# Two of 27 embedding lookups as one-hot products on TensorE, with the per-sample products in four bursts

## The chip, the cores and the metric

One core of a Trainium2 chip. The metric is device time in microseconds (us) of one execution of the kernel, as a median of several.

## The reference

```python
e = jnp.stack([tbl_f[ids[:, f]] for f in range(27)], axis=1)      # (2048, 27, 128), float32
inter = jnp.einsum('bfd,bgd->bfg', e, e)[:, TRIU_I, TRIU_J]       # 351 pairs of features per sample
h = jnp.concatenate([e.reshape(2048, -1), inter, dense_ctx], axis=1)   # (2048, 3823)
h = jnp.maximum(h @ W_top1 + b_top1, 0.0)                         # 512 wide
h = jnp.maximum(h @ W_top2 + b_top2, 0.0)                         # 256 wide
y = h @ W_top3                                                    # (2048, 1)
```

The tables have 1,000 to 125,000 rows of 128 numbers; tables 2 and 7 have 1,000 rows.

## The kernel before

The 2048 samples go in 16 tiles of 128. For each tile GpSimd issues 27 indirect DMAs, one for each feature, which fetch 128 rows each; TensorE transposes them in seven chunks of up to four features. Every float32 product of the two layers is taken as three passes of a rounded format: ScalarE writes the high part, VectorE the rest, and TensorE multiplies high by high, high by rest and rest by high. The 27 by 27 products of each sample (`gram`) run on the transposed rows once a tile is complete, all 128 samples in a row, and then go through VectorE and ScalarE to become three more blocks of the first layer. All weights stay in SBUF; the weight pairs are split into high part and rest during the first tile. TensorE's order is fixed by the program: the end of the previous tile is woven into the beginning of the next, and `rows`, from which TensorE transposes, has one buffer per feature, which a gather may overwrite once its chunk is transposed.

Of the kernel before, what the change touches and what calls it, by code (L numbers as in the profile page):

```python
# [21 lines left out]
CHUNK = 4  # L22
CHUNKS = [list(range(f, min(f + CHUNK, FEATURES))) for f in range(0, FEATURES, CHUNK)]
HALF_CHUNK = CHUNK // 2
NQ = len(CHUNKS)

# [14 lines left out]
W_AHEAD = 3  # L41
# [3 lines left out]
def extra_rows():  # L45

    flat = [(FEATURES + 1) * f + k for f in range(RUNS) for k in range(1, DIST + 1)]
    flat += [(FEATURES + 1) * f + DIST + 1 for f in range(HALF)]
    rows = []
    for v in flat:  # L50
        i, j = sorted(divmod(v, FEATURES))
        rows.append(FEATURES * DIM + i * FEATURES - i * (i + 1) // 2 + j - i - 1)
    assert sorted(rows) == list(range(FEATURES * DIM, FEATURES * DIM + PAIRS))
    return rows


class Tile:


    def __init__(self, t, parity):  # L60
        self.t, self.parity = t, parity
# [10 lines left out]
def tile_of(t):  # L72
    return Tile(t, t % 2)
# [9 lines left out]
def build(nc, ids, dense, tables, weights, b2, w3, out):  # L83
    with ExitStack() as ctx:
# [24 lines left out]
        ids_sb = sb("ids_sb", [P, TILES * FEATURES], I32)  # L109
        dense_sb = sb("dense_sb", [P, TILES * DENSE])  # L110
        rows = sb("rows", [P, FEATURES, DIM])
# [3 lines left out]
        emb_lo = [sb(f"emb_lo{b}", [P, CHUNK * P], F32R) for b in range(2)]  # L115

        prod32 = sb("prod32", [P, FEATURES, BLOCK32])
        prod = sb("prod", [P, FEATURES * FEATURES])
        extra = sb("extra", [P, EXTRAS])
        extra_hi = sb("extra_hi", [P, EXTRAS], F32R)  # L120
        extra_lo = sb("extra_lo", [P, EXTRAS], F32R)
        h1 = sb("h1", [P, H1])
        h1T_hi = sb("h1T_hi", [P, H1], F32R)
        h1T_lo = sb("h1T_lo", [P, H1], F32R)
        h2 = sb("h2", [P, H2])
        h2w = sb("h2w", [P, H2])
        y = sb("y", [P, TILES])
        y_rows = sb("y_rows", [TILES, P])
# [9 lines left out]
        ids_loaded = sem("ids_loaded")  # L138
        dense_loaded = sem("dense_loaded")
# [4 lines left out]
        cleared = sem("cleared")  # L144
        w_hi_ready = sem("w_hi_ready")
        w_high_ready = sem("w_high_ready")
# [22 lines left out]
        y_transposed = sem("y_transposed")  # L169
        y_rows_ready = sem("y_rows_ready")  # L170
# [4 lines left out]
        def _(sp):  # L175
            sp.dma_start(ids_sb[:, :], ids[:, :]).then_inc(ids_loaded, 16)
# [11 lines left out]
            sp.wait_ge(y_rows_ready, 1)  # L188
            sp.dma_start(out[:, :], y_rows[:, :]).then_inc(stored, 16)
# [3 lines left out]
        def _(pool):  # L193
# [4 lines left out]
                                    base=0, pattern=[[-1, P]], channel_multiplier=1).then_inc(ident_ready, 1)  # L198

            def step(tile, prev, n):  # L200
# [4 lines left out]
                for q, features in enumerate(CHUNKS):  # L205
# [5 lines left out]
                    for f in features:  # L211
                        nc.gpsimd.indirect_dma_start(  # L212
                            rows[:, f, :], None, tables[f],
                            bass.IndirectOffsetOnAxis(
                                ap=ids_sb[:, tile.t * FEATURES + f:tile.t * FEATURES + f + 1], axis=0),
                        ).then_inc(gathered[q], 16)
# [4 lines left out]
        def _(act):  # L221
            def split_weights(j):
                act.wait_ge(w_loaded[j % W_AHEAD], 16 * (j // W_AHEAD + 1))
                if j >= 1:

                    act.wait_ge(w_lo_ready, 2 * j)
                for k, bank in enumerate((misc, second)):
                    nc.scalar.copy(bank[:, :].bitcast(F32R), w_raw[:, 2 * j + k, :]).then_inc(w_high_ready, 1)  # L228
                nc.scalar.copy(w_hi[:, 2 * j:2 * j + 2, :], w_raw[:, 2 * j:2 * j + 2, :]).then_inc(w_hi_ready, 1)  # L229

# [18 lines left out]
            def extras_hi(prev, n):  # L249
                act.wait_ge(extra_transposed, prev.t + 1)  # L250
                if n >= 2:

                    act.wait_ge(acc_ready, prev.t)
                nc.scalar.copy(extra_hi[:, :], misc[:, :EXTRAS]).then_inc(extra_hi_ready, 1)

            def relu1(prev, n):
# [4 lines left out]
                nc.scalar.activation(h1[:, :], acc[prev.parity][:, :], ACT.Relu).then_inc(h1_ready, 1)  # L261

            def h1_hi(prev, n):
                act.wait_ge(h1_transposed, prev.t + 1)
                if n >= 2:

                    act.wait_ge(second_ready, prev.t)
                nc.scalar.copy(h1T_hi[:, :], misc[:, :]).then_inc(h1T_hi_ready, 1)  # L268

            def step(tile, prev, n):  # L270

                before = {0: compact_products, 1: extras_hi, 2: relu1, 3: h1_hi}
                for q in range(NQ):
                    if n == 0:
                        split_weights(2 * q)
                        split_weights(2 * q + 1)
                    if prev is not None and q in before:
                        before[q](prev, n)
                    if tile is not None:
                        embedding_hi(tile, q, n)  # L280
                if n == 0:
                    for j in range(2 * NQ, W_PAIRS):
                        split_weights(j)

            over_unrolled(act, step)

            act.wait_ge(y_transposed, 1)
            nc.scalar.copy(y_rows[:, :], misc[0:TILES, :P]).then_inc(y_rows_ready, 1)

        @block.vector  # L290
        def _(dve):

            nc.vector.memset(gram[:, :, :], 0.0).then_inc(cleared, 1)
            nc.vector.memset(extra[:, ONE_AT:], 0.0).then_inc(cleared, 1)
            dve.wait_ge(cleared, 2)
            nc.vector.memset(extra[:, ONE_AT:ONE_AT + 1], 1.0).then_inc(cleared, 1)

            def split_weights(j):
                dve.wait_ge(w_hi_ready, j + 1)
                for k, bank in enumerate((misc, second)):  # L300
                    dve.wait_ge(w_high_ready, 2 * j + k + 1)
                    nc.vector.tensor_tensor(w_lo[:, 2 * j + k, :], w_raw[:, 2 * j + k, :], bank[:, :],  # L302
                                            ALU.subtract).then_inc(w_lo_ready, 1)

            def embedding_raw(tile, q, n):
# [4 lines left out]
                if q == 0 and n >= 2:  # L310

                    dve.wait_ge(gram_ready, tile.t - 1)
                f0 = CHUNKS[q][0]
                nc.vector.tensor_copy(  # L314
                    embT_v[tile.parity][:, :, f0:f0 + count],
# [33 lines left out]
            def extras_lo(prev, n):  # L349
                dve.wait_ge(extra_hi_ready, prev.t + 1)  # L350
                nc.vector.tensor_tensor(extra_lo[:, :], misc[:, :EXTRAS], extra_hi[:, :].bitcast(F32),
                                        ALU.subtract).then_inc(extra_lo_ready, 1)

            def h1_lo(prev, n):

                dve.wait_ge(h1T_hi_ready, prev.t + 1)
                nc.vector.tensor_tensor(h1T_lo[:, :], misc[:, :], h1T_hi[:, :].bitcast(F32),  # L357
                                        ALU.subtract).then_inc(h1T_lo_ready, 1)

            def last_layers(prev, n):  # L360
# [6 lines left out]
                nc.vector.tensor_tensor(h2[:, :], second[:, :H2], b2_sb[:, :], ALU.add).then_inc(h2_ready, 1)  # L367
                dve.wait_ge(h2_ready, prev.t + 1)
                nc.vector.scalar_tensor_tensor(out=h2w[:, :], in0=h2[:, :], scalar=0.0, in1=w3_sb[:, :],
# [3 lines left out]
            def step(tile, prev, n):  # L373

                before = {0: [products_by_sample, extras], 1: [extras_lo], 3: [h1_lo], 4: [last_layers]}
                for q in range(NQ):
                    if n == 0:
                        split_weights(2 * q)
                        split_weights(2 * q + 1)
                    if prev is not None:  # L380
                        for work in before.get(q, []):
                            work(prev, n)
                    if tile is not None and q < NQ - 1:
                        embedding_lo(tile, q)
                        embedding_raw(tile, q, n)
                    elif tile is not None:

                        embedding_raw(tile, q, n)
                        embedding_lo(tile, q)
                if n == 0:  # L390
                    for j in range(2 * NQ, W_PAIRS):
                        split_weights(j)
# [4 lines left out]
        def _(pe):  # L397
# [19 lines left out]
            def multiply_rows(tile, q, n, start=0, stop=None):  # L417

                if n == 0:

                    pe.wait_ge(w_lo_ready, 4 * q + 4)
# [4 lines left out]
                for a, f in list(enumerate(CHUNKS[q]))[start:stop]:  # L426
# [4 lines left out]
                if stop is None:  # L431
                    last.then_inc(multiplied, 1)

            def products(prev, n):

                pe.wait_ge(raw_ready, prev.t * NQ + NQ)
                if n == 1:
                    pe.wait_ge(cleared, 1)
                else:

                    pe.wait_ge(prod32_ready, prev.t)
                for s in range(BLOCK32):
                    for c in range(P // BLOCK32):
                        e = embT_v[prev.parity][:, BLOCK32 * c + s, :]
                        last = nc.tensor.matmul(gram[BLOCK32 * c:BLOCK32 * c + FEATURES, s, 0:FEATURES],  # L445
                                                e, e, start=True, stop=True)
                last.then_inc(gram_ready, 1)

            def transpose_extras(prev, n):
                if n == 1:  # L450
                    pe.wait_ge(cleared, 3)

                    pe.wait_ge(w_lo_ready, 2 * W_PAIRS)
                pe.wait_ge(extra_ready, prev.t * 3 + 3)
                if n >= 2:

                    pe.wait_ge(h1T_lo_ready, prev.t)
# [5 lines left out]
            def multiply_extras(prev, n):  # L463
                if n == 1:
                    pe.wait_ge(w_lo_ready, 2 * W1_PAIRS)
# [3 lines left out]
                for x in blocks:  # L469
                    hi_passes(acc[prev.parity][:, :], extra_hi[:, parts[x]], w_hi[:, FEATURES + x, :],  # L470
                              w_lo[:, FEATURES + x, :], False)
                pe.wait_ge(extra_lo_ready, prev.t + 1)
                for x in blocks:
                    last = lo_pass(acc[prev.parity][:, :], extra_lo[:, parts[x]], w_hi[:, FEATURES + x, :],
# [10 lines left out]
            def second_layer(prev, n):  # L485
                if n == 1:
                    pe.wait_ge(w_lo_ready, 2 * W_PAIRS)
                else:

                    pe.wait_ge(h2_ready, prev.t)  # L490
                pe.wait_ge(h1T_hi_ready, prev.t + 1)
# [69 lines left out]
```

## Time and profile before

| | before |
|---|---|
| time, median of 3 (us) | 567.07 (567.06 to 568.83) |
| the profiled execution's own time (us) | 567.68 |
| its span (us) | 565.9 |
| busy: TensorE, GpSimd, VectorE, ScalarE (us) | 493.4, 408.9, 219.9, 134.1 |
| mean granted TensorE clock | 0.979 |
| from one 512-column product to the next, in a run of them, in most of the trace (us) | 0.23 |
| start of the last tile's gram products, in the chain of waits (us) | 547.39 |

Busy time counts instructions that run; an engine that is waiting for a semaphore, or that issues DMAs, is not counted. The chain of waits is followed back from the last instruction: at each step to what released it. "issue" is time in which an engine waited for nothing that the profile shows.

### The profile page before, as it was taken

Reading aid. Unit: us, or ns where it says so; the run is one execution under the profiler, and the core shown is the slowest. Engines: PE = TensorE matmul, PEld = TensorE weight load, DVE = VectorE, ACT = ScalarE, POOL = GpSimd, SP = SyncE. Lnnn points to the kernel's source line nnn. Section 1 sums busy time; section 2 is a strip of 40 time slices with the busy share of each in tenths; the row PEclk is TensorE's granted clock in tenths of the full one; section 3 lists DMA queues with packets and bytes.
Section 4 is the critical chain, followed back from the end, with each engine's and each line's share of the span. In section 5 each row is a group of like instructions: output and inputs, shape, how many; then the busy total and the mean of one; then the engine's idle time right before and its main releaser. Section 6 shows DMA issues by size and latency. Waiting matters only on the chain.

```text
span 565.9 us, 14202 instructions
## 1 busy us (share of the span) xinstructions
PE 493.4 (87%) x6273; PEld 399.0 (71%) x6273; DVE 219.9 (39%) x403; ACT 134.1 (24%) x226; POOL 408.9 (72%) x438
## 2 busy tenths in 40 slices
PE   0764998999999998989998898989889898988976
PEld 0543786878788786878786786867768686776755
DVE  3555542334344343434344333334333343334322
ACT  4666321112121212112121111212112031211111
POOL 5777777777777777777777777777777777777730
PEclk9988998999999998999999899999989999999999
DMA  6667211111111112111111112111112111111110
GB/s 233 182 203 195 69 54 56 52 57 52 53 52 57 54 52 59 52 53 57 53 53 56 54 51 58 53 53 57 52 54 57 53 51 56 54 52 55 56 29 2
DMA packets 18844, 38.24 MB, mean 68 GB/s; under 512 B 7248, under 2 KB 7776, under 8 KB 18784
## 3 DMA queue, kind: packets, MB, share of 16 engines
q0 software_dynamic: 13824, 28.34, 17.5%
q1 hardware_dynamic: 4960, 9.01, 5.2%
q8 instruction: 49, 0.80, 0.6%
q14 instruction: 11, 0.09, 0.1%
HBM read 37.31 MB, written 0.01 MB: 66 GB/s over the span
## 4 chain that ended last, share of the span: by engine, by line
PE 38%; POOL 34%; issue 15%; ACT 5%; DMA 4%; DVE 4%; POOLq 0%; ACTq 0%; DVEq 0%
POOL rows L212 34%; PE acc L411 9%; PE acc L412 8%; PE acc L415 8%; PE gram L445 6%; PE trans L407 4%; DVE w_lo L302 3%; DMA rows<-table,ids_sb 3%; ACT w_hi L229 2%; ACT second L228 1%; ACT misc L228 1%; PE misc L482 1%; PE misc L460 1%; PE second L411 1%; PE second L415 1%
## 5 line engine op out<-in xcount | busy, mean ns | idle before, releaser
L212 POOL DMA_INDIRECT rows<-table,ids_sb x432 | 408.3, 945 | 134.2 <-issue 127.1
L411 PE MATMUL acc<-w_hi,emb_hi 128*128 128x512 f32 x432 | 187.3, 434 | 8.2 <-DVE emb_lo L323 8.2
L412 PE MATMUL acc<-w_lo,emb_hi 128*128 128x512 f32 x432 | 174.1, 403 | 1.0 <-issue 1.0
L415 PE MATMUL acc<-w_hi,emb_lo 128*128 128x512 f32 x432 | 173.5, 402 | 0.0
L323 DVE TENSOR_TENSOR emb_lo<-trans,emb_hi 128x512 fp32r<-128x512 f32 (+1 forms) x112 | 74.9, 669 | 123.5 <-ACT emb_hi L238 122.8
L238 ACT CAST emb_hi<-trans 128x512 fp32r<-128x512 f32 (+1 forms) x112 | 63.9, 570 | 172.3 <-PE trans L407 171.9
L411 PEld LDWEIGHTS acc<-w_hi,emb_hi 128*128 128x128 f32 x432 | 83.6, 193 | 23.2 <-DVE w_lo L302 9.0
L415 PEld LDWEIGHTS acc<-w_hi,emb_lo 128*128 128x128 f32 x432 | 83.3, 193 | 20.4
L412 PEld LDWEIGHTS acc<-w_lo,emb_hi 128*128 128x128 f32 x432 | 84.1, 195 | 14.6 <-issue 1.3
L407 PE MATMUL trans<-ident,rows 128*128 128x128 f32 x432 | 68.0, 279 | 28.5 <-DMA rows<-table,ids_sb 28.5
L314 DVE COPY embT<-trans 128x512 f32<-128x512 f32 (+1 forms) x112 | 74.4, 664 | 30.3 <-ACT emb_hi L238 30.3
L407 PEld LDWEIGHTS trans<-ident,rows 128*128 128x128 f32 x432 | 52.6, 143 | 46.2 <-DMA rows<-table,ids_sb 25.5
L445 PE MATMUL gram<-embT 128*27 128x27 f32 x4096 | 56.4, 197 | 30.0 <-issue 20.9
L445 PEld LDWEIGHTS gram<-embT 128*27 128x27 f32 x4096 | 46.5, 107 | 44.1 <-issue 30.8
L332 DVE STREAM_TRANSPOSE prod<-gram 128x864 f32<-128x864 f32 x16 | 17.3, 1082 | 75.0 <-PE gram L445 69.9
L246 ACT COPY prod<-prod 128x729 f32<-128x729 f32 x16 | 12.9, 804 | 110.0 <-DVE prod L332 110.0
L261 ACT ACTIVATE h<-acc 128x512 f32<-128x512 f32 x16 | 9.6, 597 | 67.1 <-PE acc L415 67.1
L357 DVE TENSOR_TENSOR h1T_lo<-misc,h1T_hi 128x512 fp32r<-128x512 f32 x16 | 11.1, 691 | 32.0 <-ACT h1T_hi L268 32.0
L302 DVE TENSOR_TENSOR w_lo<-w_raw,misc 128x512 fp32r<-128x512 f32 x16 | 11.0, 688 | 29.6 <-ACT w_hi L229 29.6
L367 DVE TENSOR_TENSOR h<-second,b_sb 128x256 f32<-128x256 f32 x16 | 6.8, 424 | 33.5 <-PE second L415 33.5
L412 PE MATMUL acc<-w_lo,extra_hi 128*128 128x512 f32 x48 | 19.0, 396 | 0.0
L411 PE MATMUL acc<-w_hi,extra_hi 128*128 128x512 f32 x48 | 19.0, 396 | 0.0
(39 smaller groups left out, 242.3 us busy)
## 6 DMA issues: line engine op xcount, KB each, us to landing
w_raw<-weights SPq DMA_DIRECT2D x16, 512.0 KB, 3.7
rows<-table,ids_sb POOLq DMA_INDIRECT x432, 2.5
ids_sb<-ids SPq DMA_DIRECT2D x1, 216.0 KB, 2.6
b_sb<-b SPq DMA_DIRECT2D x1, 128.0 KB
w_sb<-w SPq DMA_DIRECT2D x1, 128.0 KB
dense_sb<-dense SPq DMA_DIRECT2D x1, 128.0 KB
out<-y_rows SPq DMA_DIRECT2D x1, 8.0 KB, 1.4
```

The costliest lines, as they stand in the source:

```text
L212: nc.gpsimd.indirect_dma_start(rows[:, f, :], None, tables[f], bass.IndirectOffsetOnAxis(ap=ids_sb[:, tile.t * FEATURES + f:tile.t * FEATU ...
L238: nc.scalar.copy(emb_hi[b][:, :width], trans[b][:, :width]).then_inc(hi_ready, 1)
L246: nc.scalar.copy(prod[:, :].rearrange("p (g f) -> p g f", f=FEATURES), prod32[:, :, 0:FEATURES]).then_inc(prod_ready, 1)
L302: nc.vector.tensor_tensor(w_lo[:, 2 * j + k, :], w_raw[:, 2 * j + k, :], bank[:, :], ALU.subtract).then_inc(w_lo_ready, 1)
L314: nc.vector.tensor_copy(embT_v[tile.parity][:, :, f0:f0 + count], trans[b][:, :count * P].rearrange("d (f s) -> d s f", f=count)).then_inc ...
L323: nc.vector.tensor_tensor(emb_lo[b][:, :width], trans[b][:, :width], emb_hi[b][:, :width].bitcast(F32), ALU.subtract).then_inc(lo_ready, 1)
L332: nc.vector.transpose(prod32[:, :, :], gram[:, :, 0:FEATURES].rearrange("p s g -> p g s")).then_inc(prod32_ready, 1)
L407: last = nc.tensor.transpose(trans[tile.bank(q)][:, a * P:(a + 1) * P], rows[:, f, :], ident[:, :])
L411: nc.tensor.matmul(into, hi, weight_hi, start=first, stop=False)
L412: nc.tensor.matmul(into, hi, weight_lo, start=False, stop=False)
L415: return nc.tensor.matmul(into, lo, weight_hi, start=False, stop=final)
L445: last = nc.tensor.matmul(gram[BLOCK32 * c:BLOCK32 * c + FEATURES, s, 0:FEATURES], e, e, start=True, stop=True)
```

## The change

The rows of tables 2 and 7 are no longer gathered. Both tables are loaded once, split into high part and rest, and kept in SBUF with 125 partitions by 8 blocks. For each pair of tiles VectorE compares the 256 ids of a table with the row numbers of a block, which gives a one-hot matrix, and TensorE multiplies table by one-hot matrix: 32 products of 256 columns for a pair of tiles, which deliver the rows already transposed. The other 25 features are gathered in chunks of 4, 4, 4, 4, 3, 3, 3. The gram products come in four bursts of 32 samples with long products or transposes between them, on one `embT` buffer in place of two. Besides, the weights are split through two pairs of PSUM banks in turn, all their loads are issued without waits, and the result leaves without a transposition. The diff, cut to its core:

```diff
+PICKED = [2, 7]
+GATHERED = [f for f in range(FEATURES) if f not in PICKED]
+ORDER = GATHERED + PICKED
+GATHERS = len(GATHERED)
+SIZES = [4, 4, 4, 4, 3, 3, 3]
+CHUNK = max(SIZES)
+CHUNKS = [list(range(sum(SIZES[:q]), sum(SIZES[:q + 1]))) for q in range(len(SIZES))]
 NQ = len(CHUNKS)
+ROWS = 1000
+ROW_BLOCKS = 8
+K_ROWS = ROWS // ROW_BLOCKS
+HOT_BLOCKS = 2
+TABLE_HOTS = ROW_BLOCKS // HOT_BLOCKS
+HOTS = len(PICKED) * TABLE_HOTS
+PAIR = 2 * P
...
+BURSTS = 4
+TABLE_AFTER = [3, 5]
...
+def weights_in(q):
+    return range(4) if q == 0 else range(2 * q + 2, min(2 * q + 4, W_PAIRS))
+def hots_in(tile, q):
+    if tile.t == 0:
+        return [(0, g) for g in (2 * q - 2, 2 * q - 1) if 0 <= g < HOTS]
+    if tile.parity == 0:
+        return [(tile.pair, NQ - 1 + q)] if q < HOTS - NQ + 1 else []
+    return [(tile.pair + 1, q)] if q < NQ - 1 and tile.t + 1 < TILES else []
+def picks_taken_at(tile):
+    return 5 if tile.t == 0 else 3
...
-        embT = [sb(f"embT{b}", [P, P * FEATURES]) for b in range(2)]
-        embT_v = [e[:, :].rearrange("d (s f) -> d s f", f=FEATURES) for e in embT]
+        rows = sb("rows", [P, GATHERS, DIM])
+        embT = sb("embT", [P, P, FEATURES])
...
-        second = pb("second")
-        w_loaded = [sem(f"w_loaded{s}") for s in range(W_AHEAD)]
+        picks = pb("picks")
+        gram_banks = gram[:, :, :].rearrange("p (b s) g -> p b (s g)", b=2)
+        high = [(misc[:, :], acc[1][:, :]), (gram_banks[:, 0, :], gram_banks[:, 1, :])]
...
+            def load_weights(j):
+                sp.dma_start(w_raw[:, 2 * j:2 * j + 2, :], weights[j].rearrange("p (k n) -> p k n", k=2)
+                             ).then_inc(w_loaded[j], 16)
+            def load_table(k):
+                load_pick_ids(0, k)
+                sp.dma_start(table_raw[k][:, :, :], picked_tables[k].rearrange("(p b) d -> p b d", b=ROW_BLOCKS)
+                             ).then_inc(table_loaded[k], 16)
             sp.dma_start(ids_sb[:, :], ids[:, :]).then_inc(ids_loaded, 16)
             for j in range(W_PAIRS):
-                if j >= W_AHEAD:
-                    sp.wait_ge(w_hi_ready, j - W_AHEAD + 1)
-                sp.dma_start(w_raw[:, 2 * j:2 * j + 2, :], weights[2 * j:2 * j + 2].rearrange("k p n -> p k n")
-                             ).then_inc(w_loaded[j % W_AHEAD], 16)
+                load_weights(j)
+                if j in TABLE_AFTER:
+                    load_table(TABLE_AFTER.index(j))
...
-                act.wait_ge(w_loaded[j % W_AHEAD], 16 * (j // W_AHEAD + 1))
-                if j >= 1:
-                    act.wait_ge(w_lo_ready, 2 * j)
-                for k, bank in enumerate((misc, second)):
-                    nc.scalar.copy(bank[:, :].bitcast(F32R), w_raw[:, 2 * j + k, :]).then_inc(w_high_ready, 1)
+                act.wait_ge(w_loaded[j], 16)
+                if j >= 2:
+                    act.wait_ge(w_lo_ready, 2 * j - 2)
+                for k, bank in enumerate(high[j % 2]):
+                    nc.scalar.copy(bank.bitcast(F32R), w_raw[:, 2 * j + k, :]).then_inc(w_high_ready, 1)
                 nc.scalar.copy(w_hi[:, 2 * j:2 * j + 2, :], w_raw[:, 2 * j:2 * j + 2, :]).then_inc(w_hi_ready, 1)
+            def split_table(k):
+                act.wait_ge(table_loaded[k], 16)
+                nc.scalar.copy(table_hi[k][:, :, :], table_raw[k][:, :, :]).then_inc(table_hi_ready, 1)
+            def pick_halves_hi(pair):
+                act.wait_ge(hot_used, (pair + 1) * HOTS)
+                if pair >= 1:
+                    act.wait_ge(pick_multiplied, 2 * pair)
+                nc.scalar.copy(pick_hi[:, :], picks[:, :]).then_inc(pick_hi_ready, 1)
...
+            def make_hot(pair, g):
+                k, part = divmod(g, TABLE_HOTS)
+                count = pair * HOTS + g
+                if count == 0:
+                    dve.wait_ge(numbered, 1)
+                if part == 0:
+                    dve.wait_ge(pick_ids_loaded[k], 16 * (pair + 1))
+                if count >= 2:
+                    dve.wait_ge(hot_used, count - 1)
+                for b in range(HOT_BLOCKS):
+                    row = part * HOT_BLOCKS + b
+                    nc.vector.tensor_scalar(hot[g % 2][:, b, :], pick_ids_sb[k][:, :], row_number[:, row:row + 1],
+                                            None, ALU.is_equal).then_inc(hot_ready, 1)
+            def pick_halves_lo(pair):
+                dve.wait_ge(pick_hi_ready, pair + 1)
+                nc.vector.tensor_tensor(pick_lo[:, :], picks[:, :], pick_hi[:, :].bitcast(F32),
+                                        ALU.subtract).then_inc(pick_lo_ready, 1)
+            def pick_raw(tile):
+                if tile.parity == 1:
+                    dve.wait_ge(gram_ready, tile.t)
+                nc.vector.tensor_copy(
+                    embT[:, :, GATHERS:FEATURES],
+                    picks[:, :].rearrange("d (f h s) -> d h s f", f=len(PICKED), h=2)[:, tile.parity, :, :]
+                ).then_inc(pick_raw_ready, 1)
...
+            def pick_rows(pair, g):
+                k, part = divmod(g, TABLE_HOTS)
+                if pair == 0:
+                    pe.wait_ge(table_lo_ready, k + 1)
+                elif g == 0:
+                    pe.wait_ge(pick_lo_ready, pair)
+                    pe.wait_ge(pick_raw_ready, 2 * pair)
+                pe.wait_ge(hot_ready, (pair * HOTS + g + 1) * HOT_BLOCKS)
+                into = picks[:, k * PAIR:(k + 1) * PAIR]
+                for b in range(HOT_BLOCKS):
+                    row = part * HOT_BLOCKS + b
+                    nc.tensor.matmul(into, table_hi[k][:, row, :], hot[g % 2][:, b, :], start=row == 0, stop=False)
+                    last = nc.tensor.matmul(into, table_lo[k][:, row, :], hot[g % 2][:, b, :], start=False,
+                                            stop=row == ROW_BLOCKS - 1)
+                last.then_inc(hot_used, 1)
+            def multiply_picks(prev, n):
+                if n == 1:
+                    pe.wait_ge(w_lo_ready, FEATURES)
+                pe.wait_ge(pick_lo_ready, prev.pair + 1)
+                for k in range(len(PICKED)):
+                    part = slice(k * PAIR + prev.parity * P, k * PAIR + (prev.parity + 1) * P)
+                    hi_passes(acc[prev.parity][:, :], pick_hi[:, part], w_hi[:, GATHERS + k, :],
+                              w_lo[:, GATHERS + k, :], False)
+                    last = lo_pass(acc[prev.parity][:, :], pick_lo[:, part], w_hi[:, GATHERS + k, :], False)
+                last.then_inc(pick_multiplied, 1)
...
+            def products(prev, n, burst):
+                if burst == 0:
+                    pe.wait_ge(raw_ready, prev.t * NQ + NQ)
+                    pe.wait_ge(pick_raw_ready, prev.t + 1)
+                    if n == 1:
+                        pe.wait_ge(gram_cleared, 1)
+                    else:
+                        pe.wait_ge(prod32_ready, prev.t)
+                each = BLOCK32 // BURSTS
+                for s in range(burst * each, (burst + 1) * each):
                     for c in range(P // BLOCK32):
-                        e = embT_v[prev.parity][:, BLOCK32 * c + s, :]
+                        e = embT[:, BLOCK32 * c + s, :]
                         last = nc.tensor.matmul(gram[BLOCK32 * c:BLOCK32 * c + FEATURES, s, 0:FEATURES],
                                                 e, e, start=True, stop=True)
-                last.then_inc(gram_ready, 1)
...
-                    products(prev, n)
-                    multiply_rows(prev, NQ - 2, n - 1, start=HALF_CHUNK)
+                if tile is None:
+                    products(prev, n, 0)
+                    products(prev, n, 1)
+                    multiply_rows(prev, NQ - 1, n - 1)
+                    products(prev, n, 2)
+                    products(prev, n, 3)
+                    multiply_picks(prev, n)
+                elif prev is not None:
+                    products(prev, n, 0)
+                    multiply_rows(prev, NQ - 1, n - 1)
+                    products(prev, n, 1)
+                    multiply_picks(prev, n)
+                    products(prev, n, 2)
                 if tile is not None:
                     transpose_rows(tile, 0, n)
-                if prev is not None:
-                    multiply_rows(prev, NQ - 1, n - 1, stop=HALF_CHUNK)
-                    transpose_extras(prev, n)
-                    multiply_rows(prev, NQ - 1, n - 1, start=HALF_CHUNK)
+                if tile is not None and prev is not None:
+                    products(prev, n, 3)
                 if tile is not None:
                     transpose_rows(tile, 1, n)
...
-                after = {0: multiply_extras, 1: transpose_h1, 2: second_layer}
+                after = {0: transpose_extras, 1: multiply_extras, 2: transpose_h1, 4: second_layer}
                 for q in range(NQ - 1):
                     if tile is not None:
-                        multiply_rows(tile, q, n, stop=HALF_CHUNK if q == NQ - 2 else None)
+                        multiply_rows(tile, q, n)
+                        for pair, g in hots_in(tile, q):
+                            pick_rows(pair, g)
...
-            pe.wait_ge(y_ready, TILES)
-            nc.tensor.transpose(misc[0:TILES, :P], y[:, :], ident[:, :]).then_inc(y_transposed, 1)
```

## Rows read from the trace of the kernel before

**Rows 1.** Page, costliest groups: busy, mean ns | idle before, releaser

```profile
L212 POOL DMA_INDIRECT rows<-table,ids_sb x432 | 408.3, 945 | 134.2 <-issue 127.1
```

**Rows 2.** Chain of waits in order of time: start us, us, what

```profile
56.22 0.99 ACT w_hi L229
...
59.71 0.99 ACT w_hi L229
...
154.85 1.17 issue
185.63 1.15 issue
```

**Rows 3.** Timeline of TensorE, one gram stretch: start us, us, what

```profile
315.04 1.86 PE L445 MATMUL gram<-embT 128*27 128x27 f32 x114 [2.01 <-issue]
...
317.42 0.63 PE L412 MATMUL acc<-w_lo,emb_hi 128*128 128x512 f32 x1
317.84 0.51 PE L415 MATMUL acc<-w_hi,emb_lo 128*128 128x512 f32 x1
```

More of the change, by code:

```diff
@@ L21 @@
 TILES = BATCH // P
-CHUNK = 4
-CHUNKS = [list(range(f, min(f + CHUNK, FEATURES))) for f in range(0, FEATURES, CHUNK)]
-HALF_CHUNK = CHUNK // 2
-NQ = len(CHUNKS)
+PICKED = [2, 7]
[5 more added lines that the diff above has]
+CHUNKS = [list(range(sum(SIZES[:q]), sum(SIZES[:q + 1]))) for q in range(len(SIZES))]
+assert sum(SIZES) == GATHERS
+NQ = len(CHUNKS)
+ROWS = 1000
[5 more added lines that the diff above has]
+PAIR = 2 * P
 DIST = (FEATURES - 1) // 2
@@ L40 @@
 W1_PAIRS = K_BLOCKS // 2
-W_AHEAD = 3
+BURSTS = 4
+TABLE_AFTER = [3, 5]
 BLOCK32 = 32
@@ L50, in extra_rows @@
     for v in flat:
-        i, j = sorted(divmod(v, FEATURES))
+        i, j = sorted(ORDER[k] for k in divmod(v, FEATURES))
         rows.append(FEATURES * DIM + i * FEATURES - i * (i + 1) // 2 + j - i - 1)
@@ L57, with __init__ @@
 class Tile:
-    def __init__(self, t, parity):
-        self.t, self.parity = t, parity
+    def __init__(self, t, parity, pair):
+        self.t, self.parity, self.pair = t, parity, pair
     def chunks(self, q):
@@ L80, in over_unrolled, with build @@
     body(None, tile_of(TILES - 1), TILES)
-def build(nc, ids, dense, tables, weights, b2, w3, out):
+def weights_in(q):
[8 more added lines that the diff above has]
+    return 5 if tile.t == 0 else 3
+def build(nc, ids, pick_ids, dense, tables, picked_tables, weights, b2, w3, out):
     with ExitStack() as ctx:
@@ L133, in build @@
         misc = pb("misc")
-        second = pb("second")
-        w_loaded = [sem(f"w_loaded{s}") for s in range(W_AHEAD)]
+        picks = pb("picks")
+        gram_banks = gram[:, :, :].rearrange("p (b s) g -> p b (s g)", b=2)
+        high = [(misc[:, :], acc[1][:, :]), (gram_banks[:, 0, :], gram_banks[:, 1, :])]
+        w_loaded = [sem(f"w_loaded{j}") for j in range(W_PAIRS)]
         small_loaded = sem("small_loaded")
         ids_loaded = sem("ids_loaded")
+        pick_ids_loaded = [sem(f"pick_ids_loaded{k}") for k in range(len(PICKED))]
+        table_loaded = [sem(f"table_loaded{k}") for k in range(len(PICKED))]
+        table_hi_ready = sem("table_hi_ready")
+        table_lo_ready = sem("table_lo_ready")
+        numbered = sem("numbered")
+        hot_ready = sem("hot_ready")
+        hot_used = sem("hot_used")
+        pick_hi_ready = sem("pick_hi_ready")
+        pick_lo_ready = sem("pick_lo_ready")
+        pick_raw_ready = sem("pick_raw_ready")
+        pick_multiplied = sem("pick_multiplied")
         dense_loaded = sem("dense_loaded")
@@ L186, in _ @@
             sp.dma_start(dense_sb[:, :], dense[:, :]).then_inc(dense_loaded, 16)
-            sp.wait_ge(y_rows_ready, 1)
-            sp.dma_start(out[:, :], y_rows[:, :]).then_inc(stored, 16)
+            for pair in range(1, TILES // 2):
+                for k in range(len(PICKED)):
+                    load_pick_ids(pair, k)
+            sp.wait_ge(y_ready, TILES)
+            sp.dma_start(out[:, :], y[:, :]).then_inc(stored, 16)
             sp.wait_ge(stored, 16)
@@ L214, in step @@
                             bass.IndirectOffsetOnAxis(
-                                ap=ids_sb[:, tile.t * FEATURES + f:tile.t * FEATURES + f + 1], axis=0),
+                                ap=ids_sb[:, tile.t * GATHERS + f:tile.t * GATHERS + f + 1], axis=0),
                         ).then_inc(gathered[q], 16)
@@ L260, in relu1 @@
                     act.wait_ge(h1_transposed, prev.t)
-                nc.scalar.activation(h1[:, :], acc[prev.parity][:, :], ACT.Relu).then_inc(h1_ready, 1)
+                nc.scalar.activation(h1, acc[prev.parity][:, :], ACT.Relu).then_inc(h1_ready, 1)
             def h1_hi(prev, n):
                 act.wait_ge(h1_transposed, prev.t + 1)
-                if n >= 2:
-                    act.wait_ge(second_ready, prev.t)
-                nc.scalar.copy(h1T_hi[:, :], misc[:, :]).then_inc(h1T_hi_ready, 1)
+                act.wait_ge(acc_ready, prev.t + 1)
+                nc.scalar.copy(second_hi[:, :], misc[:, :]).then_inc(h1T_hi_ready, 1)
             def step(tile, prev, n):
-                before = {0: compact_products, 1: extras_hi, 2: relu1, 3: h1_hi}
+                before = {1: compact_products, 2: extras_hi, 3: relu1, 4: h1_hi}
                 for q in range(NQ):
                     if n == 0:
-                        split_weights(2 * q)
-                        split_weights(2 * q + 1)
+                        for j in weights_in(q):
+                            split_weights(j)
+                        if 1 <= q <= len(PICKED):
+                            split_table(q - 1)
                     if prev is not None and q in before:
                         before[q](prev, n)
+                    if tile is not None and tile.parity == 0 and q == picks_taken_at(tile):
+                        pick_halves_hi(tile.pair)
                     if tile is not None:
                         embedding_hi(tile, q, n)
-                if n == 0:
-                    for j in range(2 * NQ, W_PAIRS):
-                        split_weights(j)
             over_unrolled(act, step)
-            act.wait_ge(y_transposed, 1)
-            nc.scalar.copy(y_rows[:, :], misc[0:TILES, :P]).then_inc(y_rows_ready, 1)
         @block.vector
         def _(dve):
-            nc.vector.memset(gram[:, :, :], 0.0).then_inc(cleared, 1)
             nc.vector.memset(extra[:, ONE_AT:], 0.0).then_inc(cleared, 1)
-            dve.wait_ge(cleared, 2)
+            dve.wait_ge(cleared, 1)
             nc.vector.memset(extra[:, ONE_AT:ONE_AT + 1], 1.0).then_inc(cleared, 1)
@@ L299, in split_weights, with split_table @@
                 dve.wait_ge(w_hi_ready, j + 1)
-                for k, bank in enumerate((misc, second)):
+                for k, bank in enumerate(high[j % 2]):
                     dve.wait_ge(w_high_ready, 2 * j + k + 1)
-                    nc.vector.tensor_tensor(w_lo[:, 2 * j + k, :], w_raw[:, 2 * j + k, :], bank[:, :],
+                    nc.vector.tensor_tensor(w_lo[:, 2 * j + k, :], w_raw[:, 2 * j + k, :], bank,
                                             ALU.subtract).then_inc(w_lo_ready, 1)
+            def split_table(k):
+                dve.wait_ge(table_hi_ready, k + 1)
+                nc.vector.tensor_tensor(table_lo[k][:, :, :], table_raw[k][:, :, :],
+                                        table_hi[k][:, :, :].bitcast(F32), ALU.subtract).then_inc(table_lo_ready, 1)
+            def make_hot(pair, g):
[22 more added lines that the diff above has]
+                ).then_inc(pick_raw_ready, 1)
             def embedding_raw(tile, q, n):
@@ L309, in embedding_raw @@
                 dve.wait_ge(hi_ready, tile.chunks(q))
-                if q == 0 and n >= 2:
-                    dve.wait_ge(gram_ready, tile.t - 1)
+                if q == 0 and n >= 1:
+                    dve.wait_ge(gram_ready, tile.t)
                 f0 = CHUNKS[q][0]
                 nc.vector.tensor_copy(
-                    embT_v[tile.parity][:, :, f0:f0 + count],
+                    embT[:, :, f0:f0 + count],
                     trans[b][:, :count * P].rearrange("d (f s) -> d s f", f=count)).then_inc(raw_ready, 1)
@@ L373, in step @@
             def step(tile, prev, n):
-                before = {0: [products_by_sample, extras], 1: [extras_lo], 3: [h1_lo], 4: [last_layers]}
+                before = {2: extras_lo, 4: h1_lo, 6: last_layers}
                 for q in range(NQ):
                     if n == 0:
-                        split_weights(2 * q)
-                        split_weights(2 * q + 1)
-                    if prev is not None:
-                        for work in before.get(q, []):
-                            work(prev, n)
+                        for j in weights_in(q):
+                            split_weights(j)
+                        if 1 <= q <= len(PICKED):
+                            split_table(q - 1)
+                    if prev is not None and q in before:
+                        before[q](prev, n)
+                    if tile is not None:
+                        if q > 0:
+                            for pair, g in hots_in(tile, q):
+                                make_hot(pair, g)
+                        if tile.parity == 0 and q == picks_taken_at(tile):
+                            pick_halves_lo(tile.pair)
+                            pick_raw(tile)
+                        if q == NQ - 1:
+                            embedding_raw(tile, q, n)
+                            embedding_lo(tile, q)
+                        else:
+                            embedding_lo(tile, q)
+                    if prev is not None and q == 0:
+                        products_by_sample(prev, n)
@@ L383, in step @@
                     if tile is not None and q < NQ - 1:
-                        embedding_lo(tile, q)
                         embedding_raw(tile, q, n)
[L386 to L392, printed above, removed]
+                    if prev is not None and q == 0:
+                        extras(prev, n)
@@ L394, in _ @@
+                    if n == 0 and q == NQ - 1:
+                        dve.wait_ge(w_lo_ready, W_BLOCKS)
+                        nc.vector.memset(gram[:, :, :], 0.0).then_inc(gram_cleared, 1)
+                    if tile is not None and q == 0:
+                        if tile.parity == 1:
+                            pick_raw(tile)
+                        for pair, g in hots_in(tile, q):
+                            make_hot(pair, g)
             over_unrolled(dve, step)
@@ L415, in lo_pass, with multiply_rows @@
                 return nc.tensor.matmul(into, lo, weight_hi, start=False, stop=final)
-            def multiply_rows(tile, q, n, start=0, stop=None):
+            def pick_rows(pair, g):
[17 more added lines that the diff above has]
+                pe.wait_ge(pick_lo_ready, prev.pair + 1)
+                for k in range(len(PICKED)):
+                    part = slice(k * PAIR + prev.parity * P, k * PAIR + (prev.parity + 1) * P)
[3 more added lines that the diff above has]
+                last.then_inc(pick_multiplied, 1)
+            def multiply_rows(tile, q, n):
                 if n == 0:
-                    pe.wait_ge(w_lo_ready, 4 * q + 4)
+                    pe.wait_ge(w_lo_ready, CHUNKS[q][-1] + 1)
+                elif n == 1 and q == 0:
+                    pe.wait_ge(w_lo_ready, W_BLOCKS)
                 if q == 0 and n >= 2:
@@ L425, in multiply_rows @@
                 pe.wait_ge(lo_ready, tile.chunks(q))
-                for a, f in list(enumerate(CHUNKS[q]))[start:stop]:
+                for a, f in enumerate(CHUNKS[q]):
                     part = slice(a * P, (a + 1) * P)
@@ L517, in step @@
                 for q in range(NQ - 1):
                     if tile is not None:
-                        multiply_rows(tile, q, n, stop=HALF_CHUNK if q == NQ - 2 else None)
+                        multiply_rows(tile, q, n)
+                        for pair, g in hots_in(tile, q):
+                            pick_rows(pair, g)
                     if prev is not None and q in after:
@@ L555 @@
           for name, a in arrays.items()}
-    out = nc.dram_tensor("out", (TILES, P), F32, kind="ExternalOutput").ap()
-    build(nc, ap["ids"], ap["dense"], [ap[f"table{f}"] for f in range(FEATURES)], ap["weights"],
+    out = nc.dram_tensor("out", (P, TILES), F32, kind="ExternalOutput").ap()
+    build(nc, ap["ids"], ap["pick_ids"], ap["dense"], [ap[f"table{f}"] for f in GATHERED],
+          [ap[f"table{f}"] for f in PICKED], ap["weights"],
           ap["b2"], ap["w3"], out)
     r = run_bass_kernel_spmd(nc, [arrays], core_ids=[0])
-    return r.results[0]["out"].reshape(BATCH, 1)
+    return r.results[0]["out"].T.reshape(BATCH, 1)
```

97 lines of the change are left out of this document (51 added, 46 removed).

## The prediction

> Two limits lie close together. In the first third TensorE sets the pace: the gaps inside its gram products recur every 30.8 us, one tile [rows 2]. Later GpSimd does: a gather costs (408.3 + 127.1) / 432 = 1.24 us, 33.5 us for 27 [rows 1]. Before both, the weights are split: one pair every 3.49 us, ScalarE and VectorE in turn, sixteen pairs, to about 62 us [rows 2].
>
> Startup: with two pairs of banks ScalarE need not wait for VectorE, so a pair should cost about 2.1 us of ScalarE plus the first tile's own casts and two table casts. I expect the weights done near 46 us and the tiles some 11 us earlier.
>
> Steady state: 25 gathers take 31.0 us. TensorE loses two transposes (0.2 us) and, if shorter bursts no longer outrun their instructions, the gap of 1 to 2 us with the slow products behind it, which start 0.42 us apart where 0.23 is usual [rows 3]. It gains 32 products of 256 columns for two tiles, 1.9 us a tile at 0.12 us each, and about 0.5 us for entering and leaving three more bursts. That makes 31.5 us, and with small waits for VectorE 31.8, against a mean of 32.7 before. Both limits then nearly coincide. The tail loses the transposed result, about 1.5 us.
>
> Sum: 11 us at the start, 14 tiles of 0.9 us, 1.5 us at the end: 25 us, so 542 us.
>
> Strongest way to the other side: each of four bursts leaves TensorE at the slow pace for some products behind it, as the one does now, or VectorE's new work holds up the first chunk; three more such stretches of 0.7 us a tile give 34 us a tile and eat the startup's gain, about 573 us.
>
> I predict 542 us, 8 in 10 between 529 and 558. Chances: faster 0.89, within 0.3% 0.03, slower 0.08.

## The result and the profile after

| | before | changed |
|---|---|---|
| time, median (us) | 567.22 | 570.58 |
| ratio, 95% interval | | 1.004 (1.0024 to 1.0055) |
| span of the profiled execution (us) | 565.9 | 569.5 |
| first gram product of the whole kernel (us) | 55.55 | 67.95 |
| first gram product one tile later (us) | 87.42 | 102.41 |
| first gram product of the last tile (us) | 547.32 | 550.06 |

The kernel became slower by 0.4%. The gram products run once a tile, so their starts cut the span into comparable stretches. These are their first rows on TensorE's timeline, before and then changed (start us, us, what).

```profile
55.55 3.86 PE L445 MATMUL gram<-embT 128*27 128x27 f32 x252 [5.12 <-DVE embT L314]
...
87.42 3.61 PE L445 MATMUL gram<-embT 128*27 128x27 f32 x237
...
547.32 1.67 PE L445 MATMUL gram<-embT 128*27 128x27 f32 x176
```

```profile
67.95 0.73 PE L614 MATMUL gram<-embT 128*27 128x27 f32 x64 [2.31 <-DVE gram L523]
...
102.41 0.74 PE L614 MATMUL gram<-embT 128*27 128x27 f32 x64
...
550.06 1.27 PE L614 MATMUL gram<-embT 128*27 128x27 f32 x128
```

From the span's start to the second tile's gram the changed kernel takes 102.41 - 87.42 = 15.0 us more. The next 14 tiles take 447.65 us in place of 459.90, that is 31.98 us a tile instead of 32.85, and win 12.25 us. From the last tile's gram to the end it takes 19.4 us in place of 18.6. The sum, +15.0 - 12.25 + 0.85, is the 3.6 us between the spans.

The costliest groups of the changed kernel's page (line, engine, operation, count | busy us, mean ns | idle before it) answer to [rows 1]:

```profile
L288 POOL DMA_INDIRECT rows<-table,ids_sb x400 | 380.3, 951 | 145.6 <-issue 114.2
...
L614 PE MATMUL gram<-embT 128*27 128x27 f32 x4096 | 52.3, 192 | 3.1 <-DVE gram L523 2.3
L406 DVE TENSOR_SCALAR hot<-pick_ids_sb,row_number 125x256 fp32r<-125x256 int32 x128 | 38.7, 356 | 16.3 <-PE picks L567 16.3
```

A gather costs what it did, (380.3 + 114.2) / 400 = 1.24 us, and 25 of them fit below 32 us, so GpSimd no longer sets the pace. The gram products' idle time fell from 30.0 us to 3.1; the part of it in which they waited for nothing that the profile shows ("issue") fell from 20.9 us to 0.6. On the page of before their line is:

```profile
L445 PE MATMUL gram<-embT 128*27 128x27 f32 x4096 | 56.4, 197 | 30.0 <-issue 20.9
```

TensorE's timeline around one burst answers to [rows 3]: the long products behind a burst start 0.34 us and then 0.24 us apart, not 0.42.

```profile
329.83 0.74 PE L614 MATMUL gram<-embT 128*27 128x27 f32 x64
330.50 0.51 PE L547 MATMUL acc<-w_hi,pick_hi 128*128 128x512 f32 x1
330.84 0.40 PE L548 MATMUL acc<-w_lo,pick_hi 128*128 128x512 f32 x1
331.08 0.39 PE L551 MATMUL acc<-w_hi,pick_lo 128*128 128x512 f32 x1
```

The 0.42 us of [rows 3] is TensorE's granted clock: it was 0.50 of full speed (1.2 of 2.4 GHz) from 314.7 to 318.1 us. In the kernel before this slow pace stands behind the gram products of four tiles (at 92.8, 218.5, 315.0 and 417.3 us, after gaps of 1.51 to 2.01 us). Behind the others, one tile without such a gap set aside, the long products already start 0.33 or 0.34 us and then 0.23 or 0.24 us apart. In the changed kernel the clock was 1.00 from 72.1 to 563.6 us.

The chain of waits of the changed kernel, in order of time, shows where the startup went; it answers to [rows 2].

```profile
7.16 26.91 DMA w_raw<-weights
35.20 0.65 ACT w_hi L305
...
61.48 0.97 ACT w_hi L305
62.45 1.01 ACT gram L304 x2
63.46 0.98 ACT w_hi L305
64.46 1.28 DVE w_lo L385 x2
66.89 0.92 DVE gram L523
67.95 0.73 PE gram L614 x48
```

One weight load stands in the chain for 26.9 us, and the last pair is split at 65.7 us, later than the 62.0 of before. ScalarE's timeline names its long waits of the startup, in brackets:

```profile
17.41 0.58 ACT L325 CAST emb_hi<-trans 128x512 fp32r<-128x512 f32 x1 [4.11 <-PE trans L543]
20.86 0.59 ACT L304 CAST misc<-w_raw 128x512 fp32r<-128x512 f32 x1 [2.87 <-DMA w_raw<-weights]
...
34.09 0.59 ACT L304 CAST misc<-w_raw 128x512 fp32r<-128x512 f32 x1 [7.71 <-DMA w_raw<-weights]
```

It waited 2.87 us for the fifth weight pair and 7.71 us for the seventh. These are the first pairs whose loads were issued behind the load of a table.

### The profile page after: what moved, and what is told of

It is laid out like the page before. It is cut to its first block, busy times and chain, and to the rows that moved or that the text cites. A ratio compares the mean times of both kernels' runs of the same rounds, so it can differ in the third digit from the quotient of the medians.

```text
span 569.5 us, 14822 instructions
## 1 busy us (share of the span) xinstructions
PE 523.1 (92%) x6496; PEld 427.6 (75%) x6496; DVE 255.0 (45%) x557; ACT 133.8 (23%) x235; POOL 381.1 (67%) x407
## 4 chain that ended last, share of the span: by engine, by line
PE 84%; DMA 5%; DVE 4%; ACT 3%; issue 2%; SPq 1%; DVEq 0%; ACTq 0%
PE acc L547 21%; PE acc L551 19%; PE acc L548 19%; PE gram L614 7%; PE trans L543 7%; DMA w_raw<-weights 5%; PE picks L566 3%; PE picks L567 2%; DVE emb_lo L441 2%; PE misc L547 1%; PE misc L551 1%; PE misc L548 1%; PE misc L652 1%; ACT emb_hi L325 1%; PE misc L630 1%
## 5 line engine op out<-in xcount | busy, mean ns | idle before, releaser
L288 POOL DMA_INDIRECT rows<-table,ids_sb x400 | 380.3, 951 | 145.6 <-issue 114.2
L547 PE MATMUL acc<-w_hi,emb_hi 128*128 128x512 f32 x400 | 172.2, 431 | 17.3 <-DVE emb_lo L441 17.1
L548 PE MATMUL acc<-w_lo,emb_hi 128*128 128x512 f32 x400 | 161.9, 405 | 0.0
L551 PE MATMUL acc<-w_hi,emb_lo 128*128 128x512 f32 x400 | 161.8, 405 | 0.0
L548 PEld LDWEIGHTS acc<-w_lo,emb_hi 128*128 128x128 f32 x400 | 78.2, 195 | 13.9
L614 PEld LDWEIGHTS gram<-embT 128*27 128x27 f32 x4096 | 43.5, 104 | 23.4 <-issue 20.5
L406 DVE TENSOR_SCALAR hot<-pick_ids_sb,row_number 125x256 fp32r<-125x256 int32 x128 | 38.7, 356 | 16.3 <-PE picks L567 16.3
L566 PE MATMUL picks<-hot,table_hi 125*128 125x256 f32 x128 | 33.7, 287 | 1.1 <-DVE hot L406 0.4
L567 PE MATMUL picks<-hot,table_lo 125*128 125x256 f32 x128 | 32.9, 280 | 0.0
L566 PEld LDWEIGHTS picks<-hot,table_hi 125*128 125x128 f32 x128 | 24.5, 191 | 6.8 <-issue 4.0
L567 PEld LDWEIGHTS picks<-hot,table_lo 125*128 125x128 f32 x128 | 24.3, 190 | 2.2
L475 DVE TENSOR_TENSOR second_lo<-misc,second_hi 128x512 fp32r<-128x512 f32 x16 | 11.1, 692 | 29.0 <-ACT second_hi L354 29.0
## 6 DMA issues: line engine op xcount, KB each, us to landing
w_raw<-weights SPq DMA_DIRECT2D x16, 512.0 KB, 20.5
```

Source lines behind the costliest of these rows:

```text
L288: nc.gpsimd.indirect_dma_start(rows[:, f, :], None, tables[f], bass.IndirectOffsetOnAxis(ap=ids_sb[:, tile.t * GATHERS + f:tile.t * GATHER ...
L406: nc.vector.tensor_scalar(hot[g % 2][:, b, :], pick_ids_sb[k][:, :], row_number[:, row:row + 1], None, ALU.is_equal).then_inc(hot_ready, 1)
L547: nc.tensor.matmul(into, hi, weight_hi, start=first, stop=False)
L548: nc.tensor.matmul(into, hi, weight_lo, start=False, stop=False)
L551: return nc.tensor.matmul(into, lo, weight_hi, start=False, stop=final)
L566: nc.tensor.matmul(into, table_hi[k][:, row, :], hot[g % 2][:, b, :], start=row == 0, stop=False)
```

## Experiments

The first theory (A) was that sixteen weight loads in flight at once delay each other and the first gathers. Its rival (B) was the one-hot work of the first pair of tiles. VectorE makes a one-hot matrix only when TensorE has used the matrix two before it, and the rest parts of a chunk queue behind it.

**Weight loads issued three ahead**

```diff
             def load_weights(j):
+                if j >= 3:
+                    sp.wait_ge(w_hi_ready, j - 3 + 1)
```

> The changed kernel, but each weight load from the fourth on is issued only when ScalarE has split the pair three places earlier, as the kernel before did. Theory A (sixteen weight loads in flight at once make the first tile's gathers and its fifth and seventh weight pairs land late): the first chunk lands near 11.6 us instead of 16.3, a weight pair lands in 4 to 7 us instead of 20.5, the first gram burst starts near 56 us instead of 68, time about 558 us. Rival B (the first tile's one-hot work, a ring of TensorE, VectorE and ScalarE, sets the pace of the startup): the loads land early, but the first gram burst stays above 64 us, time 567 us or more.

Measured: 571.94 us, ratio to before 1.0076 (1.0052 to 1.0099), no better than the changed kernel. The median landing of a weight pair fell from 20.5 to 4.9 us, yet ScalarE waited as before for the fifth and seventh pair:

```profile
23.39 0.59 ACT L306 CAST misc<-w_raw 128x512 fp32r<-128x512 f32 x1 [4.46 <-DMA w_raw<-weights]
...
34.50 0.59 ACT L306 CAST misc<-w_raw 128x512 fp32r<-128x512 f32 x1 [5.61 <-DMA w_raw<-weights]
```

Theory A falls: the number of loads in flight is not the cause.

**The first pair's one-hot work left out**

```diff
     if tile.t == 0:
-        return [(0, g) for g in (2 * q - 2, 2 * q - 1) if 0 <= g < HOTS]
+        return []
...
+            nc.vector.memset(picks[:, :], 0.0).then_inc(picks_cleared, 1)
```

> The changed kernel with the one-hot matrices and the one-hot products of the first pair of tiles left out (the first two tiles get zeros for features 2 and 7); loads, splits and everything else as in the changed kernel. Theory A: the late loads still hold the start, only the part after 42 us gets shorter, the first gram burst near 64 us, time about 566 us. Rival B: the ring is gone, the first gram burst near 56 us, time about 558 us.

Measured: 563.38 us, ratio 0.9929 (0.9901 to 0.9957), 7.2 us below the changed kernel, between what theory A and rival B had given. TensorE's timeline:

```profile
42.06 0.77 PE L553 MATMUL acc<-w_hi,emb_hi 128*128 128x512 f32 x1 [8.26 <-DVE emb_lo L447]
...
61.41 0.73 PE L620 MATMUL gram<-embT 128*27 128x27 f32 x64 [1.92 <-DVE gram L529]
```

The third chunk's products still begin only at 42.06 us, against 42.55 in the changed kernel. What follows to the first gram shrinks from 25.40 to 19.35 us. So the one-hot work costs about 6 us after 42 us, and something else holds the time before. Its mechanism shows in the changed kernel. VectorE waits for TensorE, then makes four matrices, then the rest part:

```profile
48.73 1.14 DVE L406 TENSOR_SCALAR hot<-pick_ids_sb,row_number 125x256 fp32r<-125x256 int32 x4 [3.34 <-PE picks L567]
49.79 0.68 DVE L441 TENSOR_TENSOR emb_lo<-trans,emb_hi 128x512 fp32r<-128x512 f32 x1
```

and TensorE waits for that part in turn:

```profile
50.62 0.47 PE L547 MATMUL acc<-w_hi,emb_hi 128*128 128x512 f32 x1 [1.19 <-DVE emb_lo L441]
```

**Both edits together**

> Both edits together: weight loads issued three ahead, and the one-hot work of the first pair left out (zeros for features 2 and 7 in the first two tiles). Theory A alone would make this equal to the paced loads by themselves, about 558 us; rival B alone equal to the first pair's work left out, about 558 us; if both cost, the first gram burst comes near 50 us and the time is about 552 us. If neither does, it stays above 567 us.

Measured: 565.74 us, ratio 0.9967 (0.995 to 0.9984). Issuing three ahead gains nothing on top of the other edit; the kernel is 2.4 us slower than with that edit alone.

**The kernel before with all weight loads issued at once**

```diff
-W_AHEAD = 3
+W_AHEAD = W_PAIRS
```

> The kernel before with all sixteen weight loads issued at once and nothing else changed. Theory A: the first chunk's transposes start about 4 us later than the 11.6 us of before, and the splits wait for loads, so that the first gram products start 4 us or more later and the time is about 571 us or more. Rival B: no change beyond 0.3%, about 567 us.

Measured: 568.27 us, ratio 1.0007 (0.9993 to 1.0021). The first transposes do come later, at 13.98 us where the kernel before had 11.61, but the time is the same. That speaks against theory A a second time.

**The landing records.** Each load leaves up to sixteen parts in the trace. For the fifth and seventh weight pair, in us from the span's start:

```
                            fifth pair                           seventh pair
changed kernel              11 by 12.4, 5 from 19.8 to 20.8      11 by 18.9, 5 from 33.2 to 34.1
loads issued three ahead    11 by 15.8, 5 from 22.4 to 23.4      11 by 21.3, 5 from 33.5 to 34.5
```

In both kernels five parts are late, by 8 and 15 us in the changed kernel, whatever the number of loads in flight. The two table loads, of 125 partitions each, leave one early record each and five that come at 17.6 to 19.7 and 31.3 to 32.5 us, just ahead of those late parts. Theory C: a load of 125 partitions goes through five DMA engines only, and whatever is queued behind it there lands late. The Trainium skill, "DMA: Bandwidth & Descriptors", section "Why a DMA increments its semaphore by 16 and not by 1", states that a copy is spread over the largest number of engines, at most 16, that divides its slowest dimension: for 125 that is five, and the five late records agree. The rival (D) is that the bytes alone, weights and tables, saturate the DMA engines.

**Table loads and their ids cut into partitions 0 to 111 and 112 to 124**

```diff
+SPANS = [(0, 112), (112, 125)]
...
-                sp.dma_start(table_raw[k][:, :, :], picked_tables[k].rearrange("(p b) d -> p b d", b=ROW_BLOCKS)
-                             ).then_inc(table_loaded[k], 16)
+                for p0, p1 in SPANS:
+                    sp.dma_start(table_raw[k][p0:p1, :, :],
+                                 picked_tables[k].rearrange("(p b) d -> p b d", b=ROW_BLOCKS)[p0:p1]
+                                 ).then_inc(table_loaded[k], 16)
```

> The changed kernel with each load of a table, and of a table's ids, cut in two, partitions 0 to 111 and 112 to 124, in place of one load of 125 partitions. Theory C (a load of 125 partitions goes through five of the sixteen DMA engines only, and the weight pairs and gathers queued behind it on those five land late; in the changed kernel's landing records five of sixteen parts of the fifth weight pair come 8 us after the others): the weight pairs land with all parts within 2 us, ScalarE's waits for weights of 2.9 and 7.7 us disappear, the first gram burst starts near 58 us instead of 68, time near 561 us. Rival D (the sheer bytes, weights and tables, saturate the DMA engines): the first gram burst stays within 2 us of 68, time about 570 us.

Measured: 557.84 us, ratio 0.9819 (0.9802 to 0.9836), 12.7 us below the changed kernel, with the same bytes. All sixteen parts of the fifth pair land from 13.9 to 16.1 us, those of the seventh from 21.1 to 23.6. On ScalarE's timeline the fifth pair, at 17.63 us, no longer waits for its load, and the seventh, at 23.65 us, waits 0.52 us for its own:

```profile
17.15 0.59 ACT L329 CAST emb_hi<-trans 128x512 fp32r<-128x512 f32 x1 [3.46 <-PE trans L547]
17.63 0.60 ACT L308 CAST misc<-w_raw 128x512 fp32r<-128x512 f32 x1
...
23.65 0.59 ACT L308 CAST misc<-w_raw 128x512 fp32r<-128x512 f32 x1 [0.52 <-DMA w_raw<-weights]
```

The first gram burst comes 13.1 us sooner than in the changed kernel, and the 14 tiles behind take what they took there (538.80 - 90.35 = 448.45 us):

```profile
54.89 0.97 PE L618 MATMUL gram<-embT 128*27 128x27 f32 x64 [3.19 <-DVE gram L527]
...
90.35 0.81 PE L618 MATMUL gram<-embT 128*27 128x27 f32 x64
...
538.80 1.27 PE L618 MATMUL gram<-embT 128*27 128x27 f32 x128
```

Theory C is shown, and rival D falls. The loads of the ids were cut in the same edit as those of the tables, so their shares are not told apart.

Part of the gain comes through TensorE's granted clock. In the changed kernel it was 0.50 for 20.4 us of the time from 24.3 to 72.1 us, in four stretches, and two of these began while TensorE waited (3.70 us until 29.34, 6.42 us until 42.55). With the cut loads it was 0.50 only from 50.1 to 60.3 us in the time from 26.2 us on.

**Cut loads, and the first pair's one-hot work left out**

> The same cut loads, and the one-hot matrices and products of the first pair of tiles left out as well (zeros for features 2 and 7 in the first two tiles). If theory C and the first pair's one-hot work are the two causes of the late start, their gains add: the first gram burst comes near 51 us and the time near 553 us. If they hide each other, or if the bytes rule (rival D), it stays near the 563 us of the first pair's work left out alone.

Measured: 552.78 us, ratio 0.9738 (0.9712 to 0.9765), 5.1 us below the cut loads alone. The two causes add. The first gram burst starts at 49.77 us, once VectorE has cleared the banks of the gram products, through which the last weights were split up to 47.6 us; the second tile's follows 33.4 us later:

```profile
49.77 0.73 PE L624 MATMUL gram<-embT 128*27 128x27 f32 x64 [1.61 <-DVE gram L533]
...
83.16 0.74 PE L624 MATMUL gram<-embT 128*27 128x27 f32 x64
```

## Why the prediction was wrong

The prediction was 542 us: 11 us saved in the startup, 14 tiles of 0.9 us, 1.5 us at the end. The kernel took 570.58 us, 0.4% more than before.

**The startup is the step that failed.** The prediction said that with two pairs of banks a weight pair would cost only ScalarE's 2.1 us, that the weights would be done near 46 us, and that the tiles would run 11 us earlier. It put the arrival of the loads, and the first use of the one-hot work, at nothing. In fact the weights were split by 65.7 us, and the second tile's gram products began 15.0 us later than before, not 11 us earlier.

**The main cause is the shape of the new table loads.** The change loads two tables of 1,000 rows as 125 partitions by 8 blocks, between the weight loads. In the landing records such a load lands in five parts where a weight pair lands in sixteen, and of each weight pair queued behind it five parts land late: by 8 us for the fifth pair, by 15 us for the seventh. ScalarE, which splits the pairs in order, stood still for 2.87 and 7.71 us. With each table load, and each load of its ids, cut into 112 and 13 partitions and nothing else changed, the kernel took 557.84 us, 1.8% less than before. That edit gave back 12.7 us of the 26 us between the forecast startup and the measured one. Part of this came through TensorE's clock: in the startup the granted clock was 0.50 of full speed for 20.4 us in the changed kernel and for 10.2 us with the cut loads. The Trainium skill, "DMA: Bandwidth & Descriptors", section "Why a DMA increments its semaphore by 16 and not by 1", states that a copy is spread over the largest number of engines, at most 16, that divides its slowest dimension; for 125 partitions that is five, and the five parts of the table loads agree. The prediction costed the operations of the change and not the path of its loads.

**The second cause is the first pair's one-hot work.** For the first two tiles it falls into the startup, where VectorE also splits weights, and it makes TensorE and VectorE wait for each other once a chunk. The prediction gave the tables two casts on ScalarE there and nothing more. Left out, it saved 7.2 us with the loads as they were (563.38 us) and 5.1 us with the cut loads (552.78 us).

**Two other explanations fell.** It was not the number of weight loads in flight: issuing them three ahead left the time at 571.94 us, and issuing all at once in the kernel before left it at 568.27 us, the same within its interval (ratio 0.9993 to 1.0021). Nor was it the bytes, which the cut loads leave as they are.

**The steady state was right.** The prediction said 31.8 us a tile in place of 32.7, a gain of 12.6 us in 14 tiles. Measured between gram products it was 31.98 in place of 32.85, a gain of 12.25 us. GpSimd, with 25 gathers of 1.24 us, dropped out of the chain of waits. The gaps in the gram products went as forecast: the time in which these waited for nothing that the profile shows fell from 20.9 to 0.6 us with four bursts. The bursts were not tried without the rest of the change. TensorE now sets the pace with more work of its own, 32.0 us a tile against the 30.8 us it needed in the first third of the kernel before, so 0.9 us of the two gathers' 2.5 us was kept.

**Of the two ways to the other side, one happened in part.** The prediction feared that each of four bursts would leave the products behind it at the slow pace, 0.42 us apart. Except behind the very first burst they start 0.34 and then 0.24 us apart. The fear took the slow pace for a thing of every tile; in the kernel before it stands behind the gram products of four of the sixteen tiles, where the granted clock was 0.50, and the changed kernel held 1.00 from 72.1 to 563.6 us. The second fear, that VectorE's new work would hold up the first chunk, came true in the first tile, as the second cause, and hardly in the steady state, where TensorE waited for VectorE's rest parts 2.6 us in all.

**The tail** was forecast 1.5 us shorter and is 0.85 us longer. The final transposition is gone, but the second layer now waits for both halves of its input:

```profile
563.78 0.58 PE L547 MATMUL misc<-w_hi,second_hi 128*128 128x256 f32 x1 [1.40 <-DVE second_lo L475]
564.16 0.41 PE L548 MATMUL misc<-w_lo,second_hi 128*128 128x256 f32 x1
564.37 0.41 PE L547 MATMUL misc<-w_hi,second_hi 128*128 128x256 f32 x1
```

It waits 1.40 us for the rest part, and its products are 0.21 us apart where 0.12 us is usual, for the granted clock was 0.50 from 563.6 to 567.0 us. With the table loads cut the same wait stands, but the clock was 1.00 to the end:

```profile
552.54 0.38 PE L551 MATMUL misc<-w_hi,second_hi 128*128 128x256 f32 x1 [1.40 <-DVE second_lo L479]
552.76 0.28 PE L552 MATMUL misc<-w_lo,second_hi 128*128 128x256 f32 x1
552.87 0.28 PE L551 MATMUL misc<-w_hi,second_hi 128*128 128x256 f32 x1
```

There the tail took 18.2 us, 0.4 us less than before. So the slower clock made the tail longer than before; why the rest of the 1.5 us did not come was not tried.

**What stays open.** Even with both causes removed the kernel took 552.78 us, 11 us above the forecast. There the weights were split by 47.6 us, near the 46 of the forecast and 14.4 us sooner than before, so the price of a pair held. But the second tile's gram products come at 83.16 us, only 4.3 us sooner than before, so the step from split weights to earlier tiles failed as well. In the kernel before, the first gram products began at 55.55 us, 6.5 us ahead of the last split; the changed kernel splits through the banks of the gram products, which wait for the last split and for the clearing of these banks and begin at 49.77 us, 2.2 us after it. From there to the next tile's it takes 33.4 us in place of 31.9. Other banks for the split were not tried, and the first chunk's transposes begin at 15.8 us where they began at 11.6 before; how much of the rest hangs on each was not isolated.

## What to carry to other kernels

Before adding a load to a startup, look at how its partition count divides over the DMA engines. Here loads of 125 partitions held up loads of 128 queued behind them, and the median landing time did not show it (4.9 us in a kernel whose ScalarE still waited 5.61 us for one pair); the parts of one landing did. When a change brings a resident table or a per-group preparation, cost its first use apart from its steady use, because the first use falls where the engines that prepare it are already the limit. A forecast that one engine finishes earlier becomes a forecast for the whole kernel only after asking what else the next step waits for. In this kernel long runs of small products left gaps on TensorE, and shorter bursts between long products did not.

## What the runs showed of the hardware

Two loads of 125 partitions and 500 KB each, between loads of 128 partitions, held up the loads behind them; with these loads and the small ones of their ids cut into 112 and 13 partitions, and the same bytes, a kernel of 570.58 us took 12.7 us less. The kernel's mean rate in the second fortieth of the span rose with it, from 261 to 329 GB/s. The gram products show another surprise: in fifteen of sixteen tiles the products of 128 samples in a row stopped once, for 0.85 to 2.62 us, with nothing to wait for that the profile shows, 20.9 us in all, while bursts of 32 samples lost 0.6 us to that in the whole kernel. TensorE's granted clock stood at 1.00 or 0.50; 512-column products in a row start 0.23 us apart at the first and 0.42 to 0.43 us apart at the second, and half of the clock came behind four of these gaps, though not behind the longest, and in the startup, where it fell twice while TensorE waited.
